# Multiplying the attention mix straight from PSUM on VectorE, without ScalarE's copy of it

### What is the reference?

```python
row, col = np.triu_indices(33, k=1)
inner = x[:, row] * x[:, col]                                    # B x 528 x 128
fm = relu(einsum('bpd,ad->bpa', inner, attn_W) + attn_b)
scores = einsum('ba,bpa->bp', gnn_feature, fm)
attn = softmax(scores, axis=1)
attn_output = einsum('bp,bpd->bd', attn, inner) * 100.0
z = concatenate([gnn_feature, attn_output], axis=1)
h = concatenate([z, gnn_feature], axis=1)
h = maximum(h @ W_top1 + b_top1, 0.0)
h = maximum(h @ W_top2 + b_top2, 0.0)
y = h @ W_top3
```

### Which lines change?

ScalarE's copy is left out, with its semaphore. VectorE waits for the mix itself and takes its first operand from the two PSUM banks, as the last ten chunks do; it writes the product to the same SBUF buffer. TensorE's second wave of step 2, which waited for the copy, now waits for VectorE's product.

```diff
-            def copy_mix(u, k):
-
-                act.wait_ge(ao_ready, u + 1)
-                act.wait_ge(mix_ready, u + 3)
-                act.activation(mixed[k][:].rearrange("p q r f -> p q (r f)"), by_row(raw, 2 * MIX_SLOT), ACT.Copy
-                               ).then_inc(mix_copied, 1)
-
...
                         if j == GUESTS_AT:
-                            if mixes:
-                                copy_mix(n - MIX_BEHIND, k)
                             if turns:
                                 keep_turned(*to, again=mixes)
...
-            def finish_mix(u, t, parity, c, k, bank=None):
-
-                if bank is None:
-                    dve.wait_ge(mix_copied, u + 1)
-                    made = mixed[k][:]
-                else:
-                    dve.wait_ge(mix_ready, u + 3)
-                    dve.wait_ge(ao_ready, u + 1)
-                    made = by_row(*bank).rearrange("p q (r f) -> p q r f", f=FM)
+            def finish_mix(u, t, parity, c, k, bank):
+
+                dve.wait_ge(mix_ready, u + 3)
+                dve.wait_ge(ao_ready, u + 1)
+                made = by_row(*bank).rearrange("p q (r f) -> p q r f", f=FM)
...
                             if type(c) is int and c == 0:
-                                finish_mix(n - MIX_BEHIND, t - 2, parity, c + k + CHUNKS - 2, k)
+                                finish_mix(n - MIX_BEHIND, t - 2, parity, c + k + CHUNKS - 2, k, (raw, 2 * MIX_SLOT))
                             else:
-                                finish_mix(n - MIX_BEHIND, t - 1, 1 - parity, c + k - 2, k)
+                                finish_mix(n - MIX_BEHIND, t - 1, 1 - parity, c + k - 2, k, (raw, 2 * MIX_SLOT))
...
                     elif j == GUESTS_AT and w == 1:
                         if after_mix is not None:
-                            pe.wait_ge(mix_copied, after_mix + 1)
+                            pe.wait_ge(mix_scaled, after_mix + 1)
```

More of the change, by code:

```diff
@@ L262, in build @@
         mix_ready = sem("mix_ready")
-        mix_copied = sem("mix_copied")
         mix_scaled = sem("mix_scaled")
@@ L697, in _ @@
                 for u in late_mixes(n):
-                    finish_mix(u, u // CHUNKS, u // CHUNKS % 2, u % CHUNKS, u % 2, bank=late_home(u))
+                    finish_mix(u, u // CHUNKS, u // CHUNKS % 2, u % CHUNKS, u % 2, late_home(u))
         @block.tensor
```

### Where does the old version spend its time?

One profiled execution on the slowest core, in us unless ns is written; L12 is line 12 of the kernel. 1 busy time (PEld: TensorE's weight loads), 2 busy tenths in 40 slices (PEclk: granted clock), 3 DMA queues, 4 the chain that ended last, 5 costly groups with the idle time before them and its releaser, 6 DMA issues.

```text
span 2383.0 us, 98933 instructions
## 1 busy us (share of the span) xinstructions
PE 2338.4 (98%) x40250; PEld 1383.5 (58%) x40250; DVE 2157.5 (91%) x2078; ACT 1730.6 (73%) x2603; POOL 1110.9 (47%) x538
## 2 busy tenths in 40 slices
PE   6979999999999999999999999999999999999999
PEld 2545565655566556556655565665656556566554
DVE  4969999999999999999999999999999999999983
ACT  2757777777777777777777777777777777777762
POOL 7878818175380826538083562808447181000000
PEclk8989999999999999999999999999999999999999
DMA  5123222131222313223221322223132221212103
GB/s 184 46 71 99 66 80 74 35 112 46 83 76 67 81 39 103 56 76 81 67 72 49 99 59 74 71 70 80 48 98 55 79 74 40 87 29 69 38 15 89
DMA packets 236606, 169.20 MB, mean 71 GB/s; under 512 B 86305, under 2 KB 217889, under 8 KB 235425
## 3 DMA queue, kind: packets, MB, share of 16 engines
q1 hardware_dynamic: 219298, 128.51, 17.9%
q0 software_dynamic: 16896, 34.64, 5.8%
HBM read 115.88 MB, written 47.19 MB: 68 GB/s over the span
## 4 chain that ended last, share of the span: by engine, by line
PE 95%; POOL 3%; issue 1%; DMA 1%; DVE 0%; ACT 0%; SPq 0%; POOLq 0%; ACTq 0%; DVEq 0%
PE raw L753 74%; PE scores L765 10%; PE raw L731 5%; POOL x_b L413 3%; PE raw L720 1%; PE raw L861 1%; PE raw L825 1%; PE raw L857 1%; PE raw L816 0%; PE raw L866 0%; DMA high<-in_r_gnn_feature 0%; PE raw L721 0%; PE scores L731 0%; PE scores L773 0%; PE raw L811 0%
## 5 line engine op out<-in xcount | busy, mean ns | idle before, releaser
L753 PE MATMUL raw<-products,attn_wt 128*32 128x264 f32 x32768 | 1853.0, 387 | 8.6 <-DVE products L591 4.6
L753 PEld LDWEIGHTS raw<-products,attn_wt 128*32 128x32 f32 x32768 | 1066.8, 110 | 771.5 <-issue 11.1
L413 POOL DMA_INDIRECT x_b<-in_tbl,ids_sb x528 | 1104.9, 2093 | 865.0 <-DMA ids_sb<-in_ids 705.7
L591 DVE TENSOR_TENSOR products<-xt 128x2112 f32 (+1 forms) x512 | 1204.9, 2353 | 12.1 <-issue 7.2
L457 ACT ACTIVATE high<-raw,g_shift,g_size 128x528 f32<-128x528 f32 x1024 | 810.5, 792 | 287.9 <-PE raw L753 274.1
L457 ACT ACTIVATE low<-raw,bias 128x528 f32<-128x528 f32 x1024 | 717.6, 701 | 246.2 <-PE raw L753 242.5
L609 DVE SCALAR_TENSOR_TENSOR high<-low,g_low,high 128x528 f32<-128x528 f32 x1024 | 750.5, 766 | 106.8 <-ACT high L457 105.0
L765 PE MATMUL scores<-high,sign_col 128*32 128x264 f32 x4096 | 256.1, 391 | 1.9 <-DVE high L609 1.9
L765 PEld LDWEIGHTS scores<-high,sign_col 128*32 128x32 f32 x4096 | 120.8, 110 | 85.4 <-issue 7.3
L731 PEld LDWEIGHTS raw<-w_rows,x_mix 64*128 64x128 f32 x1968 | 119.4, 187 | 53.9 <-ACT low L457 28.5
L731 PE MATMUL raw<-w_rows,x_mix 64*128 64x64 f32 x1968 | 136.4, 278 | 0.0
(11 more groups left out here) (59 smaller groups left out, 289.2 us busy)
## 6 DMA issues: line engine op xcount, KB each, us to landing
x_mix<-x_scratch SPq DMA_DIRECT2D x128, 256.0 KB
x_turn<-x_scratch SPq DMA_DIRECT2D x120, 256.0 KB
x_scratch<-x_b SPq DMA_DIRECT2D x32, 896.0 KB, 5.0
x_b<-in_tbl,ids_sb POOLq DMA_INDIRECT x528, 2.5
weights_scratch<-folded SPq DMA_DIRECT2D x16, 512.0 KB, 4.6
w_rows<-weights_scratch SPq DMA_DIRECT2D x64, 128.0 KB
x_scratch<-x_b SPq DMA_DIRECT2D x16, 256.0 KB, 6.0
layer_scratch<-xt SPq DMA_DIRECT2D x1, 3072.0 KB, 8.8
```

What stands on the lines that cost most here:

```text
L413: pool.indirect_dma_start(x_b[:, f, :], None, tables[f], bass.IndirectOffsetOnAxis(ap=ids_sb[:, f:f + 1], axis=0)).then_inc(gathered[part] ...
L591: dve.tensor_tensor(products[parity][:].rearrange("p (q s i) -> p q s i", q=Q, i=F), left, right, ALU.mult).then_inc(products_ready, 1)
L753: last = pe.matmul(raw[UNITS * q:UNITS * (q + 1), at_ring + c, 0:HALF], attn_wt[:, UNITS * w:UNITS * (w + 1)], products[j][:, at:at + HALF ...
```

### What were the times without the change?

| what | before |
|---|---|
| median time of 3 runs | 2381.94 us (2381.39 to 2383.88) |
| profiled execution: its time, its span | 2384.79 us, 2383.0 us |
| TensorE matmuls busy | 2338.4 us (98%) |
| VectorE busy | 2157.5 us (91%) |
| ScalarE busy | 1730.6 us (73%) |
| TensorE's share of the chain that ended last | 95% |
| ScalarE's copy of the mix (L466), x118 | 70.5 us, 597 ns each |
| VectorE's product from the SBUF copy (L648), x118 | 81.5 us, 691 ns each |
| VectorE's product from PSUM (L648, the last ten chunks), x10 | 681 to 692 ns each |

### What did the forecast say?

The prediction took TensorE to bound the kernel. A loss of 0.25 us a tile, 14 times, adds 3.5 us with nothing given back, for 2385.4 us, within 2381.5 and 2389.5.

### Did it help?

The edit hardly moved the run time (+0.18%).

The changed kernel takes 2385.69 us (median of 15 runs, 2381.58 to 2389.49) against 2381.43 us for the kernel before (15 runs beside them, 2377.2 to 2383.89): a ratio of 1.0018, 95% interval 1.0011 to 1.0026, or 4.3 us more (2.6 to 6.2). The page after, in the lines that answer to the table of before (line, engine, operation, tiles, count | busy, mean ns | idle before, releaser).

The account below looks back on a forecast made before the run.

Parts of the forecast that it names:

- ScalarE's 70.5 us: ScalarE's copies that go, 70.5 us, claimed worth nothing by themselves, since ScalarE, 73% busy, is not on TensorE's chain.
- VectorE's product was said to cost the same from PSUM: VectorE's multiplication of the mix: 681 to 692 ns from PSUM against 691 ns from SBUF.
- Outside the softmax chunk: In an ordinary chunk, the product was claimed to end 0.78 us before step 2's second-wave loads: no cost.
- The loss of one wait: TensorE's loss in the softmax chunk, taken as 0.25 us a tile, 14 times: 3.5 us.
- The gap in the loads: In the softmax chunk, the product was claimed to end 0.44 us after step 2's second-wave loads would begin.
- an earlier gap of 0.52 us: Earlier in the softmax chunk, a gap in the loads, read as lengthening four steps by 0.21 us.
- The slower side: In the softmax chunk, all 0.44 us lost each of 14 times: 6.2 us, ending at 2388 us; slower: chance 0.37.

### Why was the prediction right?

**The cause of the 4.3 us.** The changed kernel lets TensorE reuse the mix's PSUM slot only after VectorE's product, and not after ScalarE's copy. In the chunk that holds the softmax, VectorE is late: in the trace after, the weight loads of step 2's second wave could go at 1215.33 us, when those of the first wave are done, and the product ends at 1215.85. Over the run TensorE's loads waited 0.60 us on average for it, 14 times, and a tile grew by 0.305 us, from 140.57 to 140.87 us: 14 x 0.305 = 4.3 us, the measured difference. With this later release put alone into the kernel before, ScalarE's copy kept, a tile took 140.86 us; with the copy left out but the product moved ahead of two additions in that one chunk, 140.57 us again. Both together show that in these tiles the release is the cause and the missing copy isn't. Behind the loop over tiles the profiled kernels without the copy lost some more, once in a launch (1.3 us in the changed kernel); whether the missing copy causes that is open, and the forecast had no term for it.

**ScalarE's 70.5 us were said to be worth nothing.** Right: nothing was gained by them. ScalarE's busy time fell by 55 us, and its wait for TensorE ahead of its next copies rose to 67.1 us, from 29.2 us for the mix's copy and those together.

**VectorE's product was said to cost the same from PSUM.** Right: 685 ns against 691 ns, as ten products of the kernel before had already shown (681 to 692 ns). The Trainium skill, "VectorE: DVE Perf Modes", "The perf-mode tier table", gives fp32 `tensor_tensor` the same single rate from SBUF and from PSUM; the trace agrees with these numbers.

**Outside the softmax chunk the product was said to come in time.** Right: the waits are 14 in all, once a tile. In the chunk behind the softmax chunk an added VectorE instruction, which moves the product by about 0.33 us, left the tile at 140.87 us; the same instruction in the softmax chunk took it to 141.18 us.

**The loss of one wait was taken as 0.25 us.** Measured 0.30 us, so the sum came to 3.5 us where 4.3 us were measured; the forecast of 2385.4 us stood beside 2385.69. That the times came within 0.3 us is partly luck: the forecast counts from 2381.94 us for the kernel before, which took 2381.43 us when it was measured beside the changed one. Two smaller errors lie in this term. The gap in the loads was put at 0.44 us and was 0.60 us on average, since the first wave's 16 loads took 0.80 us, not the 0.87 us that were scaled from a longer row, and the gap counts from the end of the last load. And the part of it that is lost was set by judgement, a little over the 0.21 us that an earlier gap of 0.52 us was read to have cost; with the 0.03 us between the two rows of that sum it is 0.24 us. The runs fit a subtraction: 0.60 us without loads cost 0.30 us, and 0.92 us cost 0.61 us, so about 0.3 us of a gap is hidden and the rest is lost whole. What hides it is the matmuls whose weights are already loaded: with the added instruction the first wave's matmuls ended, by the profile, 0.49 us after its loads, at 1212.06 and 1211.57 us. By that subtraction the gap of 0.44 us would have cost only 0.14 us; the gap put too short and the share put too high partly cancelled.

**The slower side, 6.2 us for the whole of 0.44 us lost each time,** did not come: that lead of the loads hides half of the wait. The Trainium skill, "TensorE: Matmul & The Clock Gate", "Step-by-step: what each phase is for", says that the next tile's weights load while the present matmul runs; the trace agrees, with gaps in the loads of 0.52 us and 0.60 us that cost only 0.24 us and 0.30 us.

### What carries over to other kernels?

When a copy out of PSUM is dropped, the engine that now reads PSUM directly also sets when the bank comes free: find in the trace, for each kind of chunk and not on average, whether its read ends before the next writer wants the bank. A busy engine with room in seven chunks of eight can still be late in the eighth, and only that one is paid. If the read is late there, moving it ahead of work that is not waited for yet can take the loss away: here, ahead of two additions, it brought a tile back from 140.87 to 140.57 us.

### What did the runs show of the hardware?

Two things around the steady tiles differ from one profiled execution to the next by as much as this change is worth. The first mix came at 246.64 us in that of before and 243.04 us in that of after. And where the engines leave the loop over tiles, TensorE stands still for some microseconds in which the profile shows no full cause; in the kernel before (chain):

```profile
2033.37 1.60 issue
...
2045.24 0.70 ACT low L457
2045.94 1.80 issue
```

The second of these pauses is ScalarE's, between two of its copies of the waves. In the changed kernel it comes later and lasts longer: ScalarE stands for 3.56 us, to 2070.34 us, and TensorE's loads wait 3.00 us for it. The list of waits shows this by its longest wait, before and after:

```profile
PEld raw L753 <- ACT low L457: 8.3, 17, 0.6
```

```profile
PEld raw L739 <- ACT low L456: 11.3, 18, 3.0
```

The four profiled kernels without the copy all have such a wait, of 2.6 to 3.0 us; the two with the copy have none over 0.6 us. The stretch of two tiles around the end of the loop took 3.2 us more than two steady tiles in the kernel before and 2.7 us with the release alone, but 4.5 us in the changed kernel and 4.3 to 6.3 us in the three experiments made from it. So leaving out the copy seems to cost 1 us or more here, once in a launch. With one execution of each kernel that isn't shown, and the intervals of the times are too wide to settle it. In each of the six, one transfer of an instruction queue (q14) falls within ScalarE's pause; that ScalarE waits for it isn't shown either.

So a difference of 0.2% is read from the length of a tile in the traces, and the times of many runs agree with it.
